# Query rows for the attention scores: copies between partitions by DMA in place of TensorE transposes

**Profiler page.** One profiled execution on the slowest core, in us unless ns is written; L12 is line 12 of the kernel. 1 busy time (PEld: TensorE's weight loads), 2 busy tenths in 40 slices (PEclk: granted clock), 3 DMA queues, 4 the chain that ended last, 5 costly groups with the idle time before them and its releaser, 6 DMA issues.

```text
span 1182.0 us, 25214 instructions
## 1 busy us (share of the span) xinstructions
PE 1136.2 (96%) x8869; PEld 871.0 (74%) x8869; DVE 962.5 (81%) x1837; ACT 759.7 (64%) x1510; POOL 493.2 (42%) x377
## 2 busy tenths in 40 slices
PE   9989999999999899999989999999999999999997
PEld 4556666565566555655668899999999999999983
DVE  4789877867378998757678899999999999998877
ACT  4466555566655446556844677777777777777741
POOL 2223212112022121110110378777778777778740
PEclk9999999999999999999999999999999999999999
DMA  9580000000001000003030599999999999999988
GB/s 348 204 305 1 10 10 2 10 10 15 10 1 44 11 14 10 11 21 98 24 121 30 181 259 297 304 295 301 296 293 302 298 296 299 298 297 296 293 242 302
DMA packets 75516, 190.96 MB, mean 162 GB/s; under 512 B 11640, under 2 KB 12280, under 8 KB 75184
## 3 DMA queue, kind: packets, MB, share of 16 engines
q1 hardware_dynamic: 45200, 117.64, 29.5%
q0 software_dynamic: 28672, 71.32, 24.4%
q10 hardware_dynamic: 1568, 0.99, 0.3%
HBM read 137.41 MB, written 52.51 MB: 161 GB/s over the span
## 4 chain that ended last, share of the span: by engine, by line
PE 37%; POOL 20%; DVE 13%; issue 13%; DMA 8%; ACT 5%; DVEq 3%; POOLq 0%; ACTq 0%; SPq 0%
POOL acc_dram L779 13%; PE ps L1204 9%; DMA acc_dram<-y,slots 7%; POOL xg L764 7%; PE ps L1189 5%; PE ps L1236 4%; PE ps L1149 4%; PE ps L1111 4%; DVE nmax L1662 2%; PE ps L1174 2%; DVEq L1732 1%; DVE x_lo L1868 1%; PE ps L1221 1%; ACT probs L886 1%; PE ps L1287 1%
## 5 line engine op out<-in xcount | busy, mean ns | idle before, releaser
L779 POOL DMA_INDIRECT acc_dram<-y,slots x128 | 246.2, 1923 | 80.1 <-issue 53.5
L1662 DVE TENSOR_REDUCE nmax<-ps 128x1 f32<-128x512 f32 (+3 forms) x304 | 189.9, 656 | 59.4 <-PE ps L1149 29.8
L886 ACT ACTIVATE probs<-ps 128x512 f32<-128x512 f32 (+1 forms) x320 | 158.8, 555 | 74.1 <-PE ps L1189 72.0
L730 POOL TENSOR_SCALAR_AFFINE_SELECT probs<-probs 128x512 f32<-128x512 f32 x64 | 43.7, 685 | 293.1 <-ACT probs L886 293.1
L764 POOL DMA_INDIRECT xg<-h_dram,slots x128 | 130.6, 1020 | 84.1 <-issue 73.2
L1149 PE MATMUL ps<-kpad,qpT 128*128 128x512 f32 (+3 forms) x384 | 137.1, 429 | 9.5 <-ACT kpad L866 4.6
L1387 PE MATMUL ps<-x_hi,e_gu_hi 128*112 128x256 f32 (+1 forms) x768 | 120.2, 279 | 0.0
L1387 PE MATMUL ps<-x_hi,e_gu_lo 128*112 128x256 f32 (+1 forms) x768 | 119.6, 278 | 0.0
L1189 PE MATMUL ps<-qT,kT 98*128 98x512 f32 (+1 forms) x320 | 110.5, 424 | 4.0 <-ACT probs L886 3.1
L1387 PEld LDWEIGHTS ps<-x_hi,e_gu_hi 128*112 128x112 f32 (+1 forms) x768 | 105.7, 179 | 5.9
L1387 PE MATMUL ps<-x_lo,e_gu_hi 128*112 128x256 f32 (+1 forms) x768 | 109.9, 279 | 0.0
(11 more groups left out here) (237 smaller groups left out, 2392.3 us busy)
## 6 DMA issues: line engine op xcount, KB each, us to landing
e_gu<-in_gate_up SPq DMA_DIRECT2D x64, 704.0 KB, 7.4
e_d<-in_w_down SPq DMA_DIRECT2D x64, 224.0 KB, 4.7
acc_dram<-h SPq DMA_DIRECT2D x2, 4608.0 KB, 22.7
e_d<-in_w_down SPq DMA_DIRECT2D x64, 128.0 KB, 5.4
wmod_b<-in_wmod SPq DMA_DIRECT2D x2, 2048.0 KB, 18.9
xg<-h_dram SPq DMA_DIRECT2D x16, 256.0 KB, 6.5
acc_a<-acc_dram SPq DMA_DIRECT2D x8, 512.0 KB, 9.1
acc_b<-acc_dram SPq DMA_DIRECT2D x8, 512.0 KB, 6.6
```

The costliest lines, as they stand in the source:

```text
L779: pool.indirect_dma_start(out=acc_dram[a], out_offset=bass.IndirectOffsetOnAxis(ap=slots[:, at:at + 1], axis=0), in_=y[e % 2][:, h, :], in ...
L886: act.activation(probs[:, n % PROBS, 2 * pr:2 * pr + 2, off:CW], unit_bank(2 * n + pr)[:, :, off:CW], ACT.Exp).then_inc(s_exp, 1)
L1662: dve.tensor_reduce(nmax[:, 1 if lo else 0, first:first + heads], max_view(n, heads, hi - lo), AX.X, ALU.max, negate=True).then_inc(s_max, 1)
```

**Timings so far.**

| | before |
|---|---|
| time, median of 3 | 1183.49 us |
| span of the profiled execution | 1182.0 us |
| TensorE busy | 1136.2 us (96%) |
| VectorE busy | 962.5 us (81%) |
| ScalarE busy | 759.7 us (64%) |
| GpSimd busy | 493.2 us (42%) |
| DMA traffic | 190.96 MB, 162 GB/s mean |

**Computes.**

```python
h = layernorm(x) * (1 + ca) + sa                        # x: (2, 1024, 512)
q = rmsnorm(apply_rope((h @ Wq.T) per head), w_qn)      # 16 heads x 32
k = rmsnorm(apply_rope(h @ Wk.T), w_kn)                 # one head of 32
v = h @ Wv.T
scores = jnp.einsum('bhqd,bkd->bhqk', q, k) * scale
scores = jnp.where(causal, scores, min)
out = jnp.einsum('bhqk,bkd->bhqd', softmax(scores), v)
x = x + ga * (rmsnorm(out, w_pre) @ Wo.T)
h = layernorm(x) * (1 + cb) + sb
x = x + gb * (experts(h, top 8 of 64) + shared_mlp(h))
```

**Patch.** The heads are laid out in another order (the columns of Wq are permuted), so that the four heads in one partition block of `qpT` are neighbours in `qT`, which is now laid out tile by tile. For each tile, eight DMA copies carry the high part out of `qpT` into two bands of `qT`, four carry the low part out of a new tile `qpT_lo`, and two carry the maxima, which one transpose of `nm` (32 columns) and one copy to `nmT` bring into rows. `low` on VectorE makes the low part from the transposes in PSUM and `qpT`; the keys' transpose, which uses the same PSUM bank, waits for it. The writing of zeros to the two accumulators moves from SyncE's queue to ScalarE's, at steps 24 and 36, and SyncE's list is ordered by steps as those of the other engines are.

```diff
-        qs = sb(att, "qs", [P, 2, H, QK])
+        qpT_lo = sb(att, "qpT_lo", [P, 2, NG, P], f32r)
+        nm = sb(att, "nm", [P, 2, 2, H])
+        nmT = sb(att, "nmT", [2 * H, 2, P])
...
-        qT = [sb(att, f"qT{p}", [P, H, CW], f32r) for p in range(2)]
+        qT = [sb(att, f"qT{p}", [P, CT, H, P], f32r) for p in range(2)]
...
-                 "second_high": (-1, -4, -1, 2, 0, 1, -1, 1, 0, 0, 3, 2, -2, -2, 0, -1),
+                 "low": (1, -3, -2, 1, 0, 2, -1, 1, 0, 0, 0, 1, 0, 0, 0, 0),
...
+        ROW_LOADS = 3 * GH + 2
+        QROWS_AT = 8, 0
+        QROWS_MOVED = (-9, -2, -10) + (0,) * 13
+        CLEAR_AT = 24, 36
...
+            def query_rows(t):
+                q = t // CT
+                if t >= 2:
+                    sp.wait_ge(s_rows_q[t % 2], 16 * ROW_LOADS * (t // 2))
+                sp.wait_ge(s_qp, t + 1)
+                if q >= 2 and t % CT == 0:
+                    sp.wait_ge(s_sc, 2 * steps_before(q - 1))
+                dst = qT[q % 2][:, t % CT, :, :].bitcast(f32)
+                hi, lo = qpT[:, t % 2, :, :].bitcast(f32), qpT_lo[:, t % 2, :, :].bitcast(f32)
+                for j in range(GH):
+                    heads, part = slice(NG * j, NG * j + NG), slice(HD * j, HD * j + HD)
+                    for r in range(2):
+                        sp.dma_start(dst[HD * r:HD * r + HD, heads, :], hi[part, :, :]).then_inc(s_rows_q[t % 2], 16)
+                sp.wait_ge(s_low, t + 1)
+                for j in range(GH):
+                    heads, part = slice(NG * j, NG * j + NG), slice(HD * j, HD * j + HD)
+                    sp.dma_start(dst[2 * HD:3 * HD, heads, :], lo[part, :, :]).then_inc(s_rows_q[t % 2], 16)
+
+            def maximum_rows(t):
+                q = t // CT
+                sp.wait_ge(s_nT, t + 1)
+                sp.wait_ge(s_rows_q[t % 2], 16 * (ROW_LOADS * (t // 2 + 1) - 2))
+                for a in range(2):
+                    sp.dma_start(qT[q % 2][3 * HD + a:3 * HD + a + 1, t % CT, :, :].bitcast(f32), nmT[H * a:H * a + H, t % 2, :])\
+                      .then_inc(s_rows_q[t % 2], 16)
...
+            for m in range(FIRST * H, END):
+                if m == ROWS_OUT_AT:
+                    rows_out()
+                if m == CLEAR_ROWS_AT:
+                    clear_rows()
+                if m == RELOAD_AT:
+                    sp.wait_ge(s_at, TPB)
+                    sp.dma_start(wo[:, :, :], wo_t).then_inc(s_wo, 16)
+                for t in query_rows_due(m):
+                    query_rows(t)
+                for t in stack_due(m - 1):
+                    maximum_rows(t)
+                for t, _ in tile_due(m, "turn"):
+                    store_rows(t)
...
+            def clear_sums(p):
+                act.wait_ge(s_zero, 1)
+                act.dma_start(acc_dram[p].rearrange("(t p) n -> p t n", p=P),
+                              h2[:, 0, :].unsqueeze(1).to_broadcast([P, (NTOK + EXTRA) // P, D])).then_inc(s_init, 16)
...
-            def second_high(t):
-                act.wait_ge(s_t2, t + 1)
-                act.activation(qs[:, t % 2, :, HD:2 * HD].bitcast(f32r), t2[:, 0:H, :], ACT.Copy).then_inc(s_hi2, 1)
...
             def pack_out(t):
                 act.wait_ge(s_pack, t + 1)
+                if t >= 2:
+                    act.wait_ge(s_rows_q[t % 2], 16 * (ROW_LOADS * (t // 2) - 2))
                 act.activation(qpT[:, t % 2, :, :], ps[:, pack_bank(t), :].rearrange("p (g t) -> p g t", t=P), ACT.Copy)\
                    .then_inc(s_qp, 1)
...
-            def stack_out(t, q4):
-                q = t // CT
-                if q4 == 0 and t == CT:
-                    act.wait_ge(s_rows_out, 64)
-                act.wait_ge(s_st, t * NG + q4 + 1)
-                at = t % CT * P
-                act.activation(qT[q % 2][0:QK, GH * q4:GH * q4 + GH, at:at + P],
-                               ps[0:QK, stack_bank(t), :].rearrange("p (g t) -> p g t", t=P), ACT.Copy).then_inc(s_qT, 1)
+            def stack_out(t):
+                act.wait_ge(s_st, t + 1)
+                if t >= 2:
+                    act.wait_ge(s_rows_q[t % 2], 16 * ROW_LOADS * (t // 2))
+                act.activation(nmT[:, t % 2, :], ps[0:2 * H, stack_bank(t), 0:P], ACT.Copy).then_inc(s_nT, 1)
...
             def pack_keys(t):
                 keep_warm(("pack_keys", t))
-                pe.wait_ge(s_qp, t + 1)
+                pe.wait_ge(s_low, t + 1)
...
-            def stack(t, q4):
+            def stack(t):
                 keep_warm(("stack", t))
-                if q4 == 0:
-                    if t in WARM_STACK:
-                        pe.wait_ge(s_packT, t + 2)
-                        for _ in range(WARM_STACK[t]):
-                            pe.matmul(ps[:, T_BANK, :].rearrange("p (a k) -> p a k", k=P), ones_b[:, :],
-                                      ones_b[:, :].unsqueeze(1).to_broadcast([P, 4, P]), start=True, stop=True)
-                    pe.wait_ge(s_nmax, t + 1)
-                    pe.wait_ge(s_hi2, t + 1)
-                    if t == 0:
-                        pe.wait_ge(s_rows, 1)
-                    if t >= STACK_IN_Z:
-                        pe.wait_ge(s_packT, min(t + 2, NT))
-                else:
-                    pe.wait_ge(s_qT, t * NG + q4)
-                for j in range(GH):
-                    last = pe.transpose(ps[0:QK, stack_bank(t), j * P:(j + 1) * P], qs[:, t % 2, GH * q4 + j, :], ident)
-                last.then_inc(s_st, 1)
+                if t in WARM_STACK:
+                    pe.wait_ge(s_packT, t + 2)
+                    for _ in range(WARM_STACK[t]):
+                        pe.matmul(ps[:, T_BANK, :].rearrange("p (a k) -> p a k", k=P), ones_b[:, :],
+                                  ones_b[:, :].unsqueeze(1).to_broadcast([P, 4, P]), start=True, stop=True)
+                pe.wait_ge(s_nmax, t + 1)
+                if t == 0:
+                    pe.wait_ge(s_rows, 1)
+                if t >= STACK_IN_Z:
+                    pe.wait_ge(s_packT, min(t + 2, NT))
+                pe.transpose(ps[0:2 * H, stack_bank(t), 0:P], nm[:, t % 2, :, :].rearrange("p a h -> p (a h)"), ident)\
+                  .then_inc(s_st, 1)
...
                 if g == 0 and kt == 0:
-                    pe.wait_ge(s_qT, CT * (q + 1) * NG)
+                    for p in range(2):
+                        pe.wait_ge(s_rows_q[p], 16 * ROW_LOADS * (q + 1))
...
-                    pe.matmul(unit_bank(2 * n + pr)[:, :, off:CW], kT[0:QK, b, kt * P:kt * P + P],
-                              qT[q % 2][0:QK, head:head + 2, off:CW], start=True, stop=True).then_inc(s_sc, 1)
+                    pe.matmul(unit_bank(2 * n + pr)[:, :, off:CW].rearrange("p a (c k) -> p a c k", k=P),
+                              kT[0:QK, b, kt * P:kt * P + P],
+                              qT[q % 2][0:QK, off // P:CT, head:head + 2, :].rearrange("p c a k -> p a c k"),
+                              start=True, stop=True).then_inc(s_sc, 1)
...
                 elif n == 1:
-                    if t >= 2:
-                        dve.wait_ge(s_st, (t - 1) * NG)
-                    dve.tensor_copy(q_parts[:, :, 0:HD].bitcast(f32r), t2[:, 0:H, :])
                     dve.tensor_tensor(t1[:, H, :], t2[:, H, :], wkq[:, :], ALU.mult)
...
                 else:
-                    dve.tensor_tensor(q_parts[:, :, 2 * HD:3 * HD].bitcast(f32r), t2[:, 0:H, :], q_parts[:, :, 0:HD],
-                                      ALU.subtract)
                     dve.tensor_tensor(ks[:, HD:2 * HD].bitcast(f32r), t1[:, H, :], ks[:, 0:HD], ALU.subtract)\
...
+            def low(t):
+                dve.wait_ge(s_qp, t + 1)
+                if t >= 2:
+                    dve.wait_ge(s_rows_q[t % 2], 16 * (ROW_LOADS * (t // 2) - 2))
+                dve.tensor_tensor(qpT_lo[:, t % 2, :, :], ps[:, pack_bank(t), :].rearrange("p (g t) -> p g t", t=P),
+                                  qpT[:, t % 2, :, :].bitcast(f32), ALU.subtract).then_inc(s_low, 1)
+
             def end_max(t):
-                q_parts = qs[:, t % 2, :, :]
+                slots = nmax[:, 0, :].rearrange("p (g j) -> p j g", j=GH)
+                hi, lo = (nm[:, t % 2, part, :].rearrange("p (j g) -> p j g", g=NG) for part in range(2))
                 dve.drain()
+                if t >= 2:
+                    dve.wait_ge(s_st, t - 1)
                 if t % TPB >= 4:
                     dve.tensor_tensor(nmax[:, 0, :], nmax[:, 0, :], nmax[:, 1, :], ALU.min)
                     dve.drain()
-                dve.tensor_copy(q_parts[:, :, 3 * HD].bitcast(f32r), nmax[:, 0, :])
+                dve.tensor_copy(hi.bitcast(f32r), slots)
                 dve.drain()
-                dve.tensor_tensor(q_parts[:, :, 3 * HD + 1].bitcast(f32r), nmax[:, 0, :], q_parts[:, :, 3 * HD],
-                                  ALU.subtract).then_inc(s_nmax, 1)
+                dve.tensor_tensor(lo.bitcast(f32r), slots, hi, ALU.subtract).then_inc(s_nmax, 1)
...
+    slots = np.arange(H).reshape(GH, NG).T.reshape(-1)
```

(74 more changed lines are left out.)

**Outcome.** Slower: a run takes 2.8% more time than it did.

The changed kernel takes 1216.59 us (median of 4 runs, 1214.6 to 1218.08) against 1183.61 us: a ratio of 1.0275, 95% interval 1.026 to 1.029. It is slower by 33.0 us.

What follows compares the result with a forecast made beforehand. The prediction took TensorE to set the pace in the attention part, with VectorE's row maxima next. From 1183.5 us it took 38 off and gave back about 14, a net 24, making 1159.5 us; range 1147 to 1173 us, faster 0.90.

Steps and rivals of the forecast that it cites:

- What leaves TensorE's stream shortens the end nearly one for one.: Attention part: TensorE, busy 98.56 and 92.42 of 100 us, sets the pace, so removed work shortens the time until VectorE's maxima bind.
- the gain of 38 us: TensorE: 240 fewer transposes, 256 removed against 16 small ones added, take 38 us off the time.
- 16 transposes per tile, 0.158 us each, 38 us.: TensorE: 16 transposes per tile removed, 256 in all, 16 small ones added; 240 fewer at 0.158 us are 38 us.
- VectorE stays as full as it was, and binds in part.: VectorE loses a cast and a subtraction, gains one subtraction; the stretch at 86.70 can give at most 13 us, needs about 8.
- The keys' transpose waits some 0.7 us for the subtraction, mostly covered.: Keys' transpose on TensorE: it now also waits some 0.7 us for the VectorE subtraction, mostly covered by other matmuls.
- The maxima come some five steps of about 2 us ahead of the first scores.: Each chunk: only the two copies of the maxima come late, some five steps of about 2 us before its first scores.
- The queues are nearly empty, copies of 64 KB need 2 to 4 us, twelve of them start more than a tile ahead.: DMA: of 14 copies per tile, most 64 KB taking 2 to 4 us, twelve start over a tile ahead in nearly empty queues.
- The clearing writes may delay one chunk.: DMA: two clearing writes of 4,608 KB, 22.7 us each, fall among the first copies and may delay one chunk.
- The way to a slower kernel that the prediction thought strongest: Copies queue, maxima land late, eight chunks each start 6 us late: 48 us against 38, about 1193 us; slower 0.07.
- 14 for everything: About 14 us given back: first four tiles wait, keys wait, VectorE waits for ScalarE's copy and binds in part.

**Why the prediction was wrong.**

The prediction said 1159.5 us, faster; the kernel became 33.0 us slower, 1216.59 against 1183.61 us. The main cause is a single wait at the start: the scores of the first chunk begin 27.8 us late (96.1 against 68.3 us), of which TensorE stands 22.3 us waiting for one DMA copy of the maxima. That copy stood behind twelve others in SyncE's list, and two clearing writes to memory slowed all of them; moving the writes behind the first scores gave back 19.4 us, putting the copy ahead of the twelve 13.6 us. The gain that should have stood against it did not come either: with three of four transposes left out of the kernel before, it gained 3.7 us.

**"What leaves TensorE's stream shortens the end nearly one for one."** This step failed for the gain of 38 us. It read TensorE's busy share, 98.56 of 100 us, as proof that its work set the pace. With three of four transposes taken out of the kernel before and nothing else changed, the time fell from 1183.9 to 1180.2 us. The instructions of TensorE and VectorE are woven together: matmuls for the maxima wait for VectorE to free a PSUM bank, and VectorE waits for the next matmul. Without the transposes TensorE's wait for the maxima grew from 4.4 to 9.0 us and that for the exponentials from 3.1 to 4.6, and its clock was at its lower level for part of the time; so the transposes had partly filled time that is now waited. The weight loads, busy for 313.65 of the 525.7 us between the first and the last scores while the matmuls show 501.16, were the better hint. The Trainium skill, "Trainium Kernel Development and Optimization", section "Best Practices", says to judge the distance to the limit by the share of peak arithmetic (MFU) and of weight loads, and not by matmul busy time. The runs bear it out here: a kernel whose TensorE is "busy" for 95% of a stretch gave 3.7 us for 192 transposes.

**"16 transposes per tile, 0.158 us each, 38 us."** The size of the term was too large. In the run with 168 transposes fewer in the attention part, the busy time of that line fell from 35.3 to 16.9 us, 0.11 us each; 240 of them are 26 us. The busy time of a group of four, about 0.64 us, runs on while the next matmul is under way. In the kernel before, the matmul behind a group starts 0.39 us after it:

```profile
316.51 0.64 PE L1174 MATMUL ps<-con,qs 128*98 128x128 f32 x4 [0.45 <-ACT qT L875]
316.90 0.42 PE L1149 MATMUL ps<-kpad,qpT 128*128 128x384 f32 x1
```

**"VectorE stays as full as it was, and binds in part."** Nearly true of its busy time (398.22 us between the first and last scores before the change, 391.75 after), but what binds is when its results come. The stretch in which it is fullest had been given some 8 us of the gain; it became 4.0 us longer, 79.3 in place of 75.3. With the reductions of the maxima cut to half their columns, the first-to-last-scores time fell by 10.3 us in the kernel before and by 20.8 us in the changed one whose clearing writes stand behind the first scores. So some 10.5 us of what the change freed had gone into VectorE's maxima and what comes with them: the clock of the fullest stretch, 0.96 there with full reductions, is 1.00 with short ones.

**"The keys' transpose waits some 0.7 us for the subtraction, mostly covered."** Too small. In tile 0 the subtraction stood in VectorE's list behind five instructions of the next tile, though ScalarE's copy was done at 30.46 us; in later tiles VectorE stood still for that copy, 8.4 us in all. The keys of tile 0 were turned at 34.73 in place of 30.69 us, and tile 1 was packed 5.6 us later. With the subtraction left out the time was 1202.25 us, 14.3 less: 3.9 at the first scores and 10.3 after. In order of time, the changed kernel's subtraction and the keys' transpose behind it, which had waited 3.90 us for it:

```profile
34.00 0.68 DVE L1709 TENSOR_TENSOR qpT_lo<-ps,qpT 128x512 fp32r<-128x512 f32 x1
...
34.73 0.32 PE L1182 MATMUL ps<-con,ks 128*98 128x128 f32 x1 [3.90 <-DVE qpT_lo L1709]
```

**"The maxima come some five steps of about 2 us ahead of the first scores."** Too much for the first chunk: the maxima of tile 1 are ready at 70.4 us and TensorE reaches the scores at 73.8, 3.4 us later. Even with the clearing writes out of the way it then waited 4.7 us for the copy.

**"The queues are nearly empty, copies of 64 KB need 2 to 4 us, twelve of them start more than a tile ahead."** Right from the second chunk on: after 107 us the median copy lands in 2.0 us and no scores wait for one. Wrong for the first chunk. There two clearing writes of 4.6 MB each fill the DMA engines, a copy lands in 7.2 us and its issue alone takes 1.6 us in place of 0.6. Twelve copies for tile 2, not needed before the scores of the second chunk at 138.9 us, stood in SyncE's list ahead of the two with tile 1's maxima, ready at 70.4 us and issued at 93.55, and they could start only at 74.75, when the maxima of tile 0 had landed. The Trainium skill, "DMA: Bandwidth & Descriptors", section "Issuing engines are not separate DMA queues", says that lists of different engines share the same DMA engines; the trace agrees: the writes were moved to ScalarE's list and held up SyncE's copies all the same.

**"The clearing writes may delay one chunk."** The right place, the wrong size: no time of its own stood for it in the sum, and it was the largest term: with the order of SyncE's list it made the wait of 22.3 us. Moving the writes behind the first scores gave 1197.22 us, 19.4 less; leaving them and putting the two critical copies ahead of the twelve gave 1203.0 us, 13.6 less. The way to a slower kernel that the prediction thought strongest, copies queued behind each other so that eight chunks start 6 us late each, had the right kind of wait and the wrong shape: one chunk waited 22.3 us for a copy, the other seven not at all. Its 1193 us also still counted the gain of 38 us.

**The account.** Of the 27.8 us at the first scores, 5.6 are the later packing of tile 1 and 22.3 the wait for the copy. From there to the last scores TensorE has 210 instructions fewer, some 23 us at 0.11 us each (an estimate), and the stretch ended 2.8 us longer, so some 26 us were given back, where the prediction had 14 for everything. 10.5 went through the maxima (two kernels with short reductions) and 10.3 through the subtraction and its waits (the kernel without it), if these two add up, which no run tried. The rest, about 5 us, is open. The clock has a share in all of this that no run isolates. It is at its lower level until 100 us, after the long wait, in a first chunk that takes 3.5 us more than before; and again in the stretch with the fullest VectorE, where it is granted at 0.94 instead of 1.00. With fewer transposes in the kernel before, the same stretch had 0.93, so the copies by DMA are not needed to lower it there; with short reductions in the changed kernel it had 1.00, so what it cost there is inside the 10.5 us.

**What to carry to other kernels.**

Before work is taken off an engine because it looks full, take some of it out and measure: here three quarters of the transposes were worth 3.7 of a supposed 30 us. When copies by DMA replace work on an engine, list for each critical copy what stands ahead of it on its issuing engine and what fills the DMA engines at that moment; the first round of a pipeline, when loads and clears still run, is the one to check. What a subtraction or copy added between two engines costs depends on where it stands in its engine's list: this one runs for 0.7 us and held the keys up by 3.9 us in tile 0.

**What the runs showed of the hardware.**

- A DMA copy of 64 KB between partitions takes SyncE 0.59 us to issue (median of 104 after 100 us) and lands in 2.0 us. With two clearing writes of 4.6 MB in flight, the DMA engines busy for 0.97 of the time, eight issues take 1.58 us and landings 7.2 us (medians). Full DMA engines alone did not do that to the issues: from 30 to 36 us loads kept them just as busy (1.06 in the profile), eight such copies landed in 8.4 us, and an issue took 0.59 us. The four issues behind these took 0.59 to 1.27 us, without any clearing write in flight, so what slows the issuing engine stays open.
- The granted clock was 0.69 on average from 63 to 97 us, with TensorE busy for 9.18 of 34 us, and was 1.00 through the attention part of the kernel before, up to 590 us. It went to its lower level, 1.2 in place of 2.4 GHz, after TensorE had stood waiting since 73.8 us, and was still there from 97 to 100 us, with TensorE busy throughout, before it rose. The matmuls right after the wait paid for it: 1.19 us for the first two scores, where the pair takes 0.71 us at full clock.
- The clock also fell in the stretch with the fullest VectorE, to 0.94 in the changed kernel and to 0.93 in the kernel before with fewer transposes, where the untouched kernel kept 1.00. TensorE was busy for 67.88 of 79.3, 67.17 of 76.9 and 67.01 of 75.3 us there. Leaving out three of four transposes and nothing else was enough to bring the lower level.
